# Attention scores and maxima as pairs of products on halves of TensorE's rows, with scores in two PSUM banks

### What does this kernel compute?

```python
def _L0_attn_ref(x, Wq, bq, Wk, bk, Wv, bv, Wo, bo):
    q = (x @ Wq.T + bq).reshape(b, s, NHEADS, DK)
    ...
    w = jnp.einsum('bshd,bzhd->bhsz', q, k)
    w = w / jnp.sqrt(jnp.float32(DV))
    w = jax.nn.softmax(w, axis=-1)
    vw = jnp.einsum('bhsz,bzhd->bshd', w, v)
    out = vw.reshape(b, s, NHEADS * DV) @ Wo.T + bo
...
def _L0_ffn_ref(...):
    q_scaled = (q_norm + query_embedding[None]) * jax.nn.softplus(temperature)[None]
    attn = jnp.einsum('bhqd,bhkd->bhqk', q_scaled, k) / math.sqrt(hd)
    attn = jax.nn.softmax(attn, axis=-1)
    h = jnp.einsum('bhqk,bhkd->bhqd', attn, v)
    ...
    out = h * masked_gates.sum(axis=-1, keepdims=True)
    return out @ Wp.T + bp
...
x = x + _L0_attn_ref(_layernorm(x), ...)
x = x + _L0_ffn_ref(_layernorm(x), ...)
```

### What does the change do?

Scores and maxima take 48 or 50 of TensorE's rows in one half of the array (rows 0 to 63 or 64 to 127), so that two products that follow each other stand on different halves: the two heads of a score pair, and the two key halves of one maximum. QD and KD replace STQ, STK, MXQ and MXK: each head's parts are stored twice, in rows 0 and 64, with four buffers of pairs. The maxima sum over all 48 rows instead of 24 (the first pair keeps 24). Three banks RG replace ST and XB: scores alternate between the first two, all else keeps to the third. The four banks that the last steps had for scores are gone. TensorE's order becomes: two scores, one maximum, two scores, the other maximum, the values, an odd tile. VectorE splits the maxima ahead of the transpose, which is now bf16, and ScalarE copies its result. PT has three steps, and the values are read where they are kept, without a copy. Odd tiles are read in their own step; the second layer's later bf16 parts are made by GpSimd. All loops are unrolled.

```diff
+def turn_step(p):
+
+    return 6 if p == 0 else 5
...
+for _place in range(len(PLACES)):
+    if PLACES[_place][0] == "score":
+        BANK[_place] = _scores % 2
+        _scores += 1
+    else:
+        BANK[_place] = 2
+    BEFORE[_place] = _held.get(BANK[_place])
+    _held[BANK[_place]] = _place
...
-        STQ = sb("STQ", [128, 2, 2, S], BF16)
-        STK = sb("STK", [128, 2, S], BF16)
-        MXQ = sb("MXQ", [128, 2, 2, S], BF16)
-        MXK = sb("MXK", [128, 2, S], BF16)
-        VR = sb("VR", [128, 2, VPAIR])
+        QD = sb("QD", [128, BUFS, 2, S], BF16)
+        KD = sb("KD", [128, BUFS, 2, S], BF16)
...
+            def maximum(pm, qt, hh):
+                unit = 2 * TILES * pm + 2 * qt + hh
...
+                wait(pe, mx_taken, unit - 1)
+                tokens = slice(qt * 128, (qt + 1) * 128)
+                for kh in range(2):
+                    here = slice(kh * HALF, (kh + 1) * HALF)
...
+                        rows = slice(64 * kh, 64 * kh + CROWS)
+                        queries, keys = QD[rows, pm % BUFS, hh, tokens], KD[rows, pm % BUFS, hh, here]
+                    last = nc.tensor.matmul(MX[:, hh, here], queries, keys, start=True, stop=True)
+                last.then_inc(mx_ready, 1)
...
+            def wait_bank(place):
...
+                kind, g, n = PLACES[BEFORE[place]]
+                if kind == "score":
+                    pe.wait_ge(exp_done, g + 1)
+                elif kind == "turn":
+                    pe.wait_ge(nm_ready, g + 1)
...
+            def scores(p, s, half):
...
                 for hh in range(2):
-                    j = 2 * half + hh
-                    n = 4 * TILES * p + 4 * s + j
-                    if not wide(p, s):
-                        wait(pe, exp_done, n - 1)
...
-                    nc.tensor.matmul(score_bank(p, s, j), STK[:, u, s * 128:(s + 1) * 128],
-                                     STQ[:, u, hh, half * HALF:(half + 1) * HALF],
-                                     start=True, stop=True).then_inc(st_ready, 1)
+                    place = score_at(p, s, 2 * half + hh)
+                    rows = slice(64 * hh, 64 * hh + CROWS + 2)
+                    wait_bank(place)
+                    nc.tensor.matmul(bank(place), KD[rows, i, hh, s * 128:(s + 1) * 128],
+                                     QD[rows, i, hh, half * HALF:(half + 1) * HALF],
+                                     start=True, stop=True).then_inc(ring_full, 1)
...
+            def pair(p):
                 for s in range(TILES):
...
+                    if s == turn_step(p) and p + 1 < ALL_PAIRS:
+                        turn(p + 1)
+                    scores(p, s, 0)
+                    units = [(p + ahead, qt, hh) for ahead, qt in due(p, s) for hh in range(2)
+                             if p + ahead < ALL_PAIRS]
+                    for unit in units[:1]:
+                        maximum(*unit)
+                    scores(p, s, 1)
+                    for unit in units[1:]:
+                        maximum(*unit)
                     if s > 0:
-                        values(p, u, s - 1)
...
+                        values(p, s - 1)
...
         def _(act):
+            def pair(p):
                 for s in range(TILES):
+                    if s == turn_step(p) and p + 1 < ALL_PAIRS:
+                        take_turn(p + 1)
...
+                        if j == 0:
+                            wait(act, pv_done, step - PT_STEPS + 1)
+                        nc.scalar.activation(PT[:, step % PT_STEPS, j, :], bank(place), ACT.Exp).then_inc(exp_done, 1)
+                        if s == 1 and j == 1 and p:
+                            copy_out(p - 1)
```

More of the change, by code:

```diff
@@ L34 @@
 VPAIR = 2 * TILES * VROW
-TURN_STEP = 5
+BUFS = 4
+PT_STEPS = 3
+RING = 3
 AHEAD = 4
@@ L88, in later, with score_at, turn_at, extra_place @@
     return (p + (s + steps) // TILES, (s + steps) % TILES)
[L91 to L98, removed]
+def turn_step(p):
+    return 6 if p == 0 else 5
 def extras_before(p, s=0):
     return sum(at < (p, s) for at in EXTRA)
[L105 to L110, removed]
+def score_at(p, s, j):
+    turns = min(p, ALL_PAIRS - 1) + (p < ALL_PAIRS - 1 and s >= turn_step(p))
+    return 1 + TILES * 4 * p + 4 * s + j + turns + extras_before(p, s)
+def turn_at(p):
+    return score_at(p - 1, turn_step(p - 1), 0) - 1 if p else 0
+def extra_place(p, s):
+    return score_at(p, s, 3) + 1
+PLACES = {}
+for _p in range(ALL_PAIRS):
+    PLACES[turn_at(_p)] = ("turn", _p, 0)
+    for _s in range(TILES):
+        for _j in range(4):
+            PLACES[score_at(_p, _s, _j)] = ("score", 4 * (TILES * _p + _s) + _j, 0)
+        if (_p, _s) in EXTRA:
+            PLACES[extra_place(_p, _s)] = EXTRA[_p, _s]
+assert sorted(PLACES) == list(range(len(PLACES)))
+BANK, BEFORE = {}, {}
+_held = {}
+_scores = 0
+for _place in range(len(PLACES)):
[6 more added lines that the diff above has]
+    _held[BANK[_place]] = _place
 def due(p, s):
-    if not isinstance(p, int) or p not in FIRST_STEPS:
+    if p not in FIRST_STEPS:
         return [(1 + (s + AHEAD) // TILES, (s + AHEAD) % TILES)]
@@ L265, in moe_attention_program @@
         g_dve, g_act, out_ready, out_stored = sem("g_dve"), sem("g_act"), sem("out_ready"), sem("out_stored")
[L267 to L280, removed]
         G_STEPS, G_BEFORE = 18, 5
+        MAIN, REST = 6 * 16, 2 * 16
         block = ctx.enter_context(nc.Block())
         def wait(eng, s, value):
-            if not isinstance(value, int) or value > 0:
+            if value > 0:
                 eng.wait_ge(s, value)
@@ L354, in load_shift, with load_parts @@
-            def load_shift(u):
+            def load_parts(p):
+                i = p % BUFS
+                if p >= BUFS:
+                    sp.wait_ge(ring_full, score_at(p - BUFS, TILES - 1, 3) + 1)
+                g = p // PAIRS
+                if p % PAIRS == 0 and g:
+                    sp.wait_ge(main_stored, MAIN * g)
+                    sp.wait_ge(rest_stored, REST * g)
+                for to, scratch in ((QD, qc), (KD, kc)):
+                    for hh in range(2):
+                        head = slice(DH * (2 * p + hh), DH * (2 * p + hh + 1))
+                        for half in range(2):
+                            sp.dma_start(to[64 * half:64 * half + CROWS, i, hh, :], scratch[:, head, :])\
+                              .then_inc(ld_parts[i], 16)
@@ L356, in load_shift @@
+            def load_shift(p):
+                i = p % BUFS
+                sp.wait_ge(nm_ready, p + 1)
                 for hh in range(2):
                     for part in range(2):
[L358 to L362, removed]
+                        r, n = 64 * hh + CROWS + part, 2 * TILES * part + TILES * hh
+                        sp.dma_start(QD[r:r + 1, i, hh, :], NB[n:n + TILES, p % 2, :]).then_inc(ld_shift[i], 16)
@@ L363, in store_result @@
+            def store_result(p):
+                sp.wait_ge(evac, p + 1)
                 for hh in range(2):
@@ L397, in _ @@
             store_rest(sp, 0, q=False)
+            sp.wait_ge(first_main, MAIN)
             sp.wait_ge(first_rest, REST)
-            sp.wait_ge(v_ready, 2)
-            load_scores(0, 0)
-            sp.wait_ge(nm_ready, 1)
+            sp.wait_ge(ones_ready, 2)
+            load_parts(1)
+            load_parts(0)
             load_shift(0)
[L403 to L423, removed]
-            for left in (2, 1, 0):
-                p = ALL_PAIRS - 1 - left
-                pair(p, p % 2, left=left)
+            for p in range(ALL_PAIRS):
+                if p + 2 < ALL_PAIRS:
+                    load_parts(p + 2)
+                if p == ALL_PAIRS - 3:
+                    sp.wait_ge(wl_zero, 1)
+                    for hh in range(2):
+                        for half in range(2):
+                            at, head = 32 * (2 * hh + half), DH * (H - 2 + hh)
+                            sp.dma_start(WL[at:at + DH, half, hh * OUTW:(hh + 1) * OUTW],
+                                         wmat[head:head + DH, W_COLS["p2"][0]:W_COLS["p2"][1]]).then_inc(wl_loaded, 16)
+                if p:
+                    store_result(p - 1)
+                if p + 1 < ALL_PAIRS:
+                    load_shift(p + 1)
             sp.wait_ge(on_ready, SEGMENTS - 1)
@@ L448, in _ @@
         def _(pe):
-            def maxima(pm, u, qt, it):
-                if qt == 0 and isinstance(pm, int) and pm == 0:
+            def maximum(pm, qt, hh):
+                unit = 2 * TILES * pm + 2 * qt + hh
+                if unit == 0:
                     pe.wait_ge(ld_queries, 4 * 16)
                     pe.wait_ge(ld_first, 8 * 16)
-                elif qt == 0:
-                    pe.wait_ge(ld_mx[u], 64 * (it + u))
-                for hh in range(2):
-                    wait(pe, mx_taken, 2 * TILES * pm + 2 * qt + hh - 1)
-                    for kh in range(2):
-                        here = slice(kh * HALF, (kh + 1) * HALF)
```

(228 more changed lines are left out.)

260 lines of the change are left out of this document (105 added, 155 removed).

### What does the profiler show before the change?

One profiled execution on the slowest core, in us unless ns is written; L12 is line 12 of the kernel. 1 busy time (PEld: TensorE's weight loads), 2 busy tenths in 40 slices (PEclk: granted clock), 3 DMA queues, 4 the chain that ended last, 5 costly groups with the idle time before them and its releaser, 6 DMA issues.

```text
span 846.2 us, 13658 instructions
## 1 busy us (share of the span) xinstructions
PE 799.0 (94%) x4400; PEld 250.3 (30%) x4400; DVE 684.6 (81%) x803; ACT 602.6 (71%) x1128; POOL 140.8 (17%) x115
## 2 busy tenths in 40 slices
PE   4679999999999999999999999999999999999994
PEld 2222222222222333322222333332222222222222
DVE  5898888888888977888888887888888888888657
ACT  4357677777777676677777777677777777777791
POOL 3390000000001138260000134660000200000000
PEclk9699999999999999999999999999999999999997
DMA  3423111111002110041112210133111201110020
GB/s 92 167 94 120 36 36 36 31 31 34 23 27 81 43 36 27 19 177 36 36 36 64 61 30 10 36 103 116 31 33 34 78 27 35 36 36 26 27 73 25
DMA packets 30101, 44.48 MB, mean 53 GB/s; under 512 B 6088, under 2 KB 14312, under 8 KB 30052
## 3 DMA queue, kind: packets, MB, share of 16 engines
q1 hardware_dynamic: 26132, 30.79, 12.4%
q0 software_dynamic: 3920, 13.04, 4.5%
HBM read 24.89 MB, written 16.11 MB: 48 GB/s over the span
## 4 chain that ended last, share of the span: by engine, by line
PE 82%; DVE 9%; ACT 5%; issue 2%; DMA 1%; POOL 0%; SPq 0%; ACTq 0%; DVEq 0%
PE PV L517 28%; PE ST L504 26%; PE MX L460 22%; DVE NM L787 4%; ACT PT L652 3%; ACT E L667 2%; PE XB L560 1%; DVE RDEN L1005 1%; PE XB L491 1%; PE ST L557 1%; DVE stats L867 1%; PE XB L565 1%; PE XB L578 1%; PE XB L585 1%; DVE Z L1026 0%
## 5 line engine op out<-in xcount | busy, mean ns | idle before, releaser
L787 DVE TENSOR_REDUCE NM<-MX 128x1 f32<-128x1024 f32 x512 | 601.8, 1218 | 124.4 <-PE MX L460 121.2
L652 ACT ACTIVATE PT<-ST 128x512 f32<-128x512 f32 x1002 | 545.2, 597 | 198.1 <-PE ST L504 196.1
L504 PE MATMUL ST<-STQ,STK 128*128 128x512 bf16 x1002 | 315.5, 384 | 1.3 <-ACT PT L652 0.9
L460 PE MATMUL MX<-MXK,MXQ 128*128 128x512 bf16 x1024 | 269.1, 384 | 14.4 <-DVE NM L787 7.9
L517 PE MATMUL PV<-PT,VR 128*9 128x512 f32 x2048 | 267.7, 594 | 6.5 <-ACT E L667 6.5
L504 PEld LDWEIGHTS ST<-STQ,STK 128*128 128x128 bf16 x1002 | 82.2, 97 | 295.5 <-ACT PT L652 243.7
L460 PEld LDWEIGHTS MX<-MXK,MXQ 128*128 128x128 bf16 x1024 | 99.0, 98 | 142.5 <-DVE NM L787 21.4
L1115 POOL DMA_DIRECT2D ON<-head_sums x6 | 3.3, 549 | 364.7 <-DMA head_sums<-E 195.0
L517 PEld LDWEIGHTS PV<-PT,VR 128*9 128x9 f32 x2048 | 31.3, 88 | 68.0 <-issue 66.4
L1084 POOL TENSOR_TENSOR RN<-N,half_neg 128x64 f32<-128x64 f32 x4 | 42.2, 10562 | 35.5 <-ACT N L704 35.5
L667 ACT COPY E<-PV 128x512 f32<-128x512 f32 x32 | 19.0, 592 | 1.4 <-PE PV L517 1.4
(11 more groups left out here) (139 smaller groups left out, 270.1 us busy)
## 6 DMA issues: line engine op xcount, KB each, us to landing
STQ<-q_parts SPq DMA_DIRECT2D x64, 96.0 KB
STK<-k_parts SPq DMA_DIRECT2D x64, 96.0 KB
MXQ<-q_parts SPq DMA_DIRECT2D x62, 48.0 KB
MXK<-k_parts SPq DMA_DIRECT2D x62, 48.0 KB
VR<-VA SPq DMA_DIRECT2D x32, 72.0 KB
q_parts<-QB POOLq DMA_DIRECT2D x9, 256.0 KB, 3.2
q_parts<-QB POOLq DMA_DIRECT2D x3, 768.0 KB, 6.4
k_parts<-KB POOLq DMA_DIRECT2D x9, 256.0 KB, 4.0
```

The source lines that it names most:

```text
L460: last = nc.tensor.matmul(MX[:, hh, here], MXQ[:, u, hh, qt * 128:(qt + 1) * 128], MXK[:, u, here], start=True, stop=True)
L504: nc.tensor.matmul(score_bank(p, s, j), STK[:, u, s * 128:(s + 1) * 128], STQ[:, u, hh, half * HALF:(half + 1) * HALF], start=True, stop=T ...
L652: nc.scalar.activation(PT[:, s % 2, j, :], score_bank(p, s, j), ACT.Exp)\
L787: nc.vector.tensor_reduce(NM[:, u, c:c + 1], MX[:, hh, :], AX.X, ALU.max, negate=True)\
```

### How fast was the old version?

| | before |
|---|---|
| time, median of 3 runs | 848.02 us (847.68 to 848.71) |
| span of the profiled execution | 846.2 us |
| TensorE busy | 799.0 us (94%) |
| VectorE busy | 684.6 us (81%) |
| ScalarE busy | 602.6 us (71%) |
| GpSimd busy | 140.8 us (17%) |
| chain that ended last | PE 82%, DVE 9%, ACT 5%, issue 2% |
| mean granted TensorE clock | 0.984 of full speed |

### What was predicted before the run?

The prediction took a 2.87 us loop per step through TensorE and ScalarE, closed by two score banks and two exponentials, to bound the kernel. Sum: 848 + 63 + 4 - 8 = 907 us, range 870 to 935.

### Did it help?

Change in run time: +9.9%.

The kernel became slower: 931.93 us (median of 4 runs, 928.29 to 939.64) against 848.37 us (847.68 to 849.34), a ratio of 1.0995 with a 95% interval of 1.0945 to 1.1044. The profiled execution has a span of 928.4 us; that of before had 846.2 us. The spread of the four runs goes with the mean granted TensorE clock: 0.942 in the shortest, 0.927 in the longest.

The account below looks back on a forecast made before the run.

Parts of the forecast that it names:

- The largest term, the step's: Second maximum between fourth score and value products: 1.03 / 4 = 0.26 us in 244 of 256 steps, +63 us.
- the end: Last steps, losing the four banks that ran four exponentials in 2.16 us: six steps at 2.87 us, +4 us.
- the start: Loading all parts before the first scores: left at zero, with some us either way.
- The strongest way to the other side: Second maximum free beside fourth score, hand-over 0.1 us sooner: step near 2.77, kernel 825 us; faster by over 0.2%: 0.08.
- What comes back: New maximum covers the copy of results, 32 times 0.2, -6 us; maxima's split leaves TensorE's path sooner, about -2.

### Why was the prediction right, and where its terms were off?

The prediction was 907 us, with a range of 870 to 935, and slower. The kernel takes 932 us: the range held by 3 us, and one of the four runs (939.64) lies above it. The largest term, the step's, was 12 us too large; others were missing or too small by some 37 (10 at the end, 7 at the start, 20 in pairs 10 and 18). That the time still fell into the range is in part luck.

**The main cause is the order in the loop, and it was named rightly.** The scores have two PSUM banks, so the fourth score of a step waits for the step's second exponential. Before the change all of a step's maxima were made during that wait; after it the second one stands behind the fourth score, ahead of the value products. A step went from 2.87 to 3.08 us. With nothing changed but both maxima made ahead of the third score, a step is 2.86 us and the kernel takes 872 us instead of 932: 60 of the 84 us, 42 of them in the 27 pairs of heads outside pairs 0, 10, 18 and the last two (of 32, counted from 0). With the second maximum made twice as long in that place, by putting its two products on the rows of the fourth score, a step takes 3.30 us and the kernel 996.

**The step's growth was put at 0.26 us and measured 0.21.** The prediction took a quarter of 1.03 us, the time of the four products for the maxima before the change, as one pair of products side by side. What happens is different: the first product of that maximum runs beside the fourth score, which has the other half of the rows (their weight loads both start at 406.78 us of the trace), and the second follows behind it. One product of 0.22 us stays in the loop. Either way it is the time of one product, so the size came near although the picture was another. Over the 244 steps with a maximum that is about 51 us instead of 63.

**The strongest way to the other side was half right.** It let the second maximum run beside the fourth score for nothing and the products hand over 0.1 us sooner. One product of the two does run beside it. The hand-over hardly moved: 0.43 us from the first score to its exponential before, 0.42 after (405.22 to 405.64).

**What comes back was put at 8 us; it was about 7 in those 27 pairs.** The prediction counted on the second maximum covering the copy of the results and on an earlier split of the maxima. Their 216 steps at 0.21 us would add 45 us, and 38.6 was measured. After the change a plain pair is nothing but its eight steps: 8 times 3.08 is 24.64 us, and 24.65 was measured. Before it was 8 times 2.87 and 0.3 to 0.4 us more. With both maxima ahead of the third score about 0.2 us more is left (23.06 against 8 times 2.86), so the cover by the second maximum is only a part of it.

**The end was put at +4 us and cost 14.5.** That the four score banks are lost was seen, but the term was sized too small. It counted six steps, and took for a step on four banks the 2.16 us of four exponentials that in fact still ran on two (those at 798.49, which read ST alone). Eleven steps ran on four banks, and the later ones took 1.94 us each. From the first of the eleven to the last, ScalarE's exponentials start over 22.9 us before (801.45 to 824.34) and over 33.9 after (870.14 to 904.01). Of these 11 us about 8.4 are the loop over two banks, closed again (2.86 us a step without maxima), and 2.6 are two steps of 4.13 and 4.15 us where TensorE's granted clock had fallen to 0.50. Most of the other 3.5 us lies behind the last exponentials, for the greater part at half clock too. With three banks for scores the last pair took 17.9 us instead of 25.6, and there the clock stayed at 1.00.

**The term that was missing is the clock.** The prediction worked all its terms at the full clock. Pairs 10 and 18, where the next layer's queries are projected, grew by 10.7 and 12.1 us. About 3.6 us of each is not the clock, by the steps of pair 10: ScalarE now reads the projected queries twice ahead of the next exponentials, so two steps take 4.97 us against 3.81 while the clock is still 1.00, and six steps have the 0.21 us. The other 7 to 8 us of each, an estimate, go to the half clock: TensorE is busy 2.59 of 4 us, and then its granted clock is 0.50 for about 16 us. Before the change it was 1.00 throughout these steps. The mean granted clock went from 0.984 to 0.94 over the span; counted as time at half clock that is 2 x 0.016 x 846 = 27 us before and 2 x 0.06 x 928 = 111 us after. Both clock levels and the busy share before the fall are shown; that the shorter products as such set the fall off is not. With the squares of the queries moved by a step, the clock fell in pair 10 (40.3 us) and stayed up in pair 18 (33.1 us) at the same busy share, so what sets off the single fall stays open.

**The start was left at zero and cost 6.9 us.** The first exponential comes 5.3 us later (61.99 against 56.71). The clock stands at 0.50 from 30 to 73 us, where before it was back at 1.00 by 38 but for a short fall near 56, and all parts are now loaded before the first scores; how much each of the two costs was not separated.

With the maxima put back in place 24 us of the 84 remain: 10 in pairs 10 and 18, 14 in the last two pairs, 4 at the start, less 4 in the other 27.

**Why half the products' time on TensorE bought nothing.** TensorE was busy 94% of the time before and led the chain with 82%, and yet it was not the only bound: its products need about 2.70 us of a step (an estimate: eight at 0.215 and 0.98 for the values, from its chain), and the loop over two banks and two exponentials closes in 2.87. With shorter products in the old order a step is 2.86 us, so nearly all the time saved is spent waiting for the two exponentials, 1.08 us before and after. With a third bank for the scores the loop holds one exponential, 0.59 us, a step takes 2.59 us, and the same halves bring the kernel to 807 us, 5% under the kernel before. The Trainium skill states the pattern, on the page "TensorEngine Tiling (Array Packing)", section "Performance Considerations": tiling speeds up TensorE but not the emptying of PSUM. The trace agrees: 1.08 us for two exponentials on either side of the change.

### What carries over to other kernels?

Before making an engine's work shorter, find the loop that closes in a step, and ask which of that work lies in the shadow of another engine: shortening it there brings nothing, and moving a piece of it out of the shadow costs all that it adds to the loop, here 0.21 us in 244 steps. If the loop closes through a buffer, the number of buffers decides; one more bank took an exponential out of the loop and turned 932 us into 807. And price a plan at the half clock too where TensorE will wait more than before: two pairs with the same work took 33.1 us with the clock up and 40.3 with a fall in it, and a plan worked out at the full clock alone leaves that out.

### What was not expected of the hardware?

A product on one half of the rows starts beside one on the other half even when they are of different kinds: the weights of the fourth score and of the maximum behind it begin to load at the same 406.78 us, and two products that stand on opposite halves take 0.38 to 0.39 us together, as one alone does in the run with three banks (0.38 to 0.39). The Trainium skill, page "TensorEngine Tiling (Array Packing)", section "Tiling Modes", says that different tiles can load weights and multiply in parallel; the weight loads at 406.78 agree.

The granted clock fell to 0.50 in pair 10 though TensorE's longest wait just before was 1.31 us, and in the run with the squares moved it fell in one pair and not in the other. With the second maximum's products both on the rows of the fourth score it stayed at 0.50 from 120 to 160 us, though TensorE was busy 9.49 us of every 10.
